# Attention scores: the 0.2-scaled neighbour row fetched by DMA instead of copied by ScalarE, and the second norm's Newton rounds on GpSimd

## Chip, cores and metric

One core of a Trainium2 chip runs the whole program as one launch. The metric is the device time of that core in microseconds (us). Before the change three timed runs gave 1209.2, 1209.85 and 1213.21 us; their median is 1209.85 us.

## The reference, cut to what matters

Four graphs of 512 nodes pass through two graph-attention layers (8 heads of 64 outputs), whose sum with x is normalised and sent through a mixture of experts. The change touches only the scores of attention and the reciprocal deviation of the second normalisation.

```python
e = attn_self[:, :, None] + attn_neigh[:, None, :]
e = jax.nn.leaky_relu(e, 0.2)
e = e + MASK_VAL * (1.0 - adj)[None, :, :]      # adj = layernorm(x), MASK_VAL = -1e10
alpha = jax.nn.softmax(e, axis=-1)
out = jnp.einsum('hnm,hmo->hno', alpha, feat) + b[:, None, :]
...
x = x + attention                               # two layers of it
x = x + ffn((x - m) / jnp.sqrt(v + eps))        # the second norm, then the experts
```

## The kernel before

**Tiles and units.** Attention is 8 units (graph, layer) in the order of `UNITS`: (0,0), (1,0), (0,1), (2,0), (1,1), (3,0), (2,1), (3,1). A unit has 32 tiles (8 heads of 4 row blocks), so there are 256 tiles, numbered r. A tile is 128 rows by 512 columns in f32. While unit u is computed, the terms and features of unit u+1 are prepared on the side; a layer-1 unit needs 48 more large matmuls for that than the 4 pairs of a layer-0 unit, in tiles 14 to 29 of the unit before it.

**The path of a tile.** The terms with minus signs lie as a column per row block (`scol`, already scaled) and as a row per head (`t_sb`, broadcast to 128 partitions by a DMA from the DRAM tensor `t_rows`). For each head ScalarE writes the row scaled by 0.2 into a PSUM bank (`slope_row`, L709, `t_ps`). VectorE makes z = min(t_ps + scol, t_sb) into PSUM (`slope_step`, L1021), adds the mask, writes the score into a slot of a ring in SBUF and takes its row minimum (`score_step`, L1032, a main instruction and a read of the accumulator). GpSimd turns that into minimum minus score in place (`from_max`, L501). TensorE transposes four blocks (L1426), ScalarE takes the exponential (L716), and TensorE multiplies with the features (`mix_step`, L1441). TensorE transposes two tiles ahead of the tile that it mixes. The ring has `RING` = 9 slots; VectorE may not score tile r before tile r-9 is transposed.

**Order on the engines.** Each engine has a fixed list and takes it in order. VectorE issues, for an even r, the slope steps of r and r+1, then score r, then side work, then score r+1, then side work. Its side work is a reciprocal every fourth tile (L1042), the ELU every eighth (L1055, two inputs in SBUF), the low parts of turned features (L1071), statistics (L983, L1077) and the second norm of graphs 0 to 2: statistics in tiles 14 to 17 of a unit behind a layer-1 unit, then `normal_deviation` in tile 18 (an inverse square root: a guess from bits in L1088 to L1090, then three Newton rounds of three 128x4 instructions, L1093 to L1095, each waiting for the one before), and four `normalize` (L1102) in tiles 23 to 26. GpSimd's side work, behind `from_max` of its tile, is the bias (L538), products and low parts (L510, L518, L566), masks (L542, L547) and the residual (L529). In ScalarE's list `slope_row` of a later head stands behind the exponential of a tile with r mod 4 = 3, and waits until VectorE has read the bank for the last time. SyncE issues `rows_out` (the terms of the next unit to DRAM) and `row_in` (one broadcast of 256 KB a head, two heads ahead).

**Behind attention** come the shared and the routed experts, from some 475 us to the end. There `normal_deviation` runs once more for graph 3 (`LAST`).

Of the kernel before, what the change touches and what calls it, by code (L numbers as in the profile page):

```python
# [5 lines left out]
def gat_then_experts(nc, x, ctxT, W0, as0, an0, b0, W1, as1, an1, b1, gateT, experts, out):  # L6
# [21 lines left out]
    RING = 9  # L28
# [36 lines left out]
    with ctx:  # L65
# [67 lines left out]
        t_rows = nc.dram_tensor("t_rows", [2, H, N], f32, kind="Internal").ap()  # L133
# [25 lines left out]
        with nc.sbuf_tensor("ring_far", [P, RING - 5, N], f32) as ring_far:  # L159
            pass  # L160
        ring = [ring_near[:, s, :] for s in range(5)] + [ring_far[:, s, :] for s in range(RING - 5)]
# [49 lines left out]
        sidx = sb("sidx", [P, 2], i32)  # L211
        sg = sb("sg", [P, I])
# [18 lines left out]

        LATE_AT, SOFTMAX_AT, COUNTS_AT, ENTERS_AT = 3, 8, 14, 19
# [7 lines left out]
        t_ps = f_ps[:, 2, :]  # L240
# [68 lines left out]
        inverse_ready = sem("inverse_ready")  # L309
        mask_step = sem("mask_step")  # L310
# [3 lines left out]
        slope_ready = sem("slope_ready")  # L314
# [58 lines left out]
        def _(sp):  # L373
# [23 lines left out]
            def rows_out(u):  # L397

                sp.wait_ge(prep_copied, first_step[u] + (1 if UNITS[u][1] == 0 else KC + 1))
                sp.dma_start(t_rows[u % 2], st_sb[H:2 * H, :]).then_inc(t_out, 16)  # L400
                sp.wait_ge(t_out, 16 * u + 16)

            def row_in(u, h):

                q = H * u + h
                if q >= 2:
                    sp.wait_ge(z_ready, NC * (q - 1))
                sp.dma_start(t_sb[:, q % 2, :], t_rows[u % 2, h, :].partition_broadcast(P)).then_inc(t_in[q % 2], 16)
# [66 lines left out]
        def _(pool):  # L475
# [85 lines left out]

            def first_split_low(n):

                p, a, b = SPLIT_COLS[n]
                pool.wait_ge(first_high, n + 1)
                low = nc.gpsimd.tensor_tensor(split[:, WL + a:WL + b], w_stage[:, a:b], split[:, a:b].bitcast(f32), ALU.subtract)  # L566
                if b == PIECES[p][1]:
                    low.then_inc(lo_ready, 1)
# [6 lines left out]
            for r in range(TILES + TAIL):  # L575
# [17 lines left out]
                if r % 2 == 0 and 0 <= n < len(SPLIT_COLS):  # L593
                    first_split_low(n)
                if r in (TILES, TILES + 1):
                    shared_x_low(r - TILES, r - TILES)
# [102 lines left out]
        def _(act):  # L699
# [4 lines left out]
            def slope_row(q):  # L704

                act.wait_ge(t_in[q % 2], 16 * (q // 2 + 1))
                if q >= 1:
                    act.wait_ge(z_ready, NC * q)
                nc.scalar.activation(t_ps, t_sb[:, q % 2, :], ACT.Copy, scale=SLOPE).then_inc(slope_ready, 1)  # L709
# [8 lines left out]
            def copy_terms(u):  # L718
# [3 lines left out]
                if u >= 1:  # L722
                    act.wait_ge(t_out, 16 * u)
# [60 lines left out]
            def prepare(u, at):  # L784
# [4 lines left out]
                if at == TERMS_AT:  # L789
                    copy_terms(u)  # L790
                if at == TURN_AT:
# [25 lines left out]
            copy_terms(0)  # L817
            copy_columns(0)
# [3 lines left out]
            slope_row(0)  # L822
            copy_features(0, 2)
            copy_features(0, 3)
            for r in range(TILES + TAIL):
                if r < TILES:
                    exp_step(r)
                if r == 0:
                    slope_row(1)
# [7 lines left out]
                if r % NC == 3 and (r + 5) // NC < TILES // NC:  # L837
                    slope_row((r + 5) // NC)
# [125 lines left out]
        def _(dve):  # L964
# [47 lines left out]
            def slope_step(r):  # L1012
# [4 lines left out]
                if c == 0:  # L1017
                    dve.wait_ge(slope_ready, q + 1)
                if r >= 2:
                    dve.wait_ge(e_ready, r - 1)  # L1020
                nc.vector.scalar_tensor_tensor(z_ps[:, r % 2, :], t_ps, scol[:, u % 2, c, h:h + 1], t_sb[:, q % 2, :],  # L1021
# [59 lines left out]
            def normal_deviation(g):  # L1081
# [8 lines left out]
                then(nc.vector.tensor_scalar(y.bitcast(i32), bits, -1.0, float(0x5f3759df), ALU.mult, ALU.add))  # L1090
# [6 lines left out]
            def normalize(g, c):  # L1097

                t = NC * g + c
                if c == 0:  # L1100
                    dve.wait_ge(x2_out[g], 16)
                nc.vector.tensor_scalar(x_sb[:, t, :], x_sb[:, t, :], mv[:, t, 0:1], rstd[:, t:t + 1],  # L1102
# [11 lines left out]
            NORM_FROM, NORM_WRITE = 14, 9  # L1114
# [660 lines left out]
```

## Time and profile before

| | |
|---|---|
| timed runs | 1209.2, 1209.85, 1213.21 us (median 1209.85) |
| profiled execution | 1213.92 us, of which 1212.2 us from its first to its last instruction |
| TensorE matmuls busy | 1156.7 us, 95% |
| TensorE weight loads busy | 1063.6 us, 88% |
| VectorE busy | 793.0 us, 65% |
| GpSimd busy | 655.0 us, 54% |
| ScalarE busy | 577.6 us, 48% |
| first slope step, last score of attention | 20.6 us, 463.9 us |

The shares are means over two stages with different limits: in attention VectorE and TensorE are both nearly full, behind it TensorE alone. The granted clock is a share of full speed: 1.0 is 2.4 GHz, 0.5 is 1.2 GHz. Times of instructions in the rows below are their own length; where one starts before the one ahead of it has ended, the distance of two starts is what a step costs the engine.

### The profile page before, as it was taken

How to read it: one execution, taken by the hardware profiler on the slowest of the kernel's cores; microseconds unless marked ns; L12 is line 12 of the kernel's file. 1: busy time of each engine (PE TensorE's matmuls, PEld its weight loads, DVE VectorE, ACT ScalarE, POOL GpSimd, SP SyncE). 2: the span in 40 equal slices, each digit the busy share in tenths (PEclk: the TensorE clock that was granted, in tenths of full speed). 3: DMA queues.
4: the chain of work that ended last, by engine and by line, in shares of the span. 5: the costliest groups of instructions: out<-in, count | busy, mean ns of one | idle time of the engine just before them, and what ended most of it. 6: DMA issues, size and time to landing. Idle time of an engine off the chain costs nothing.

```text
span 1212.2 us, 25980 instructions
## 1 busy us (share of the span) xinstructions
PE 1156.7 (95%) x7702; PEld 1063.6 (88%) x7703; DVE 793.0 (65%) x1682; ACT 577.6 (48%) x1301; POOL 655.0 (54%) x778
## 2 busy tenths in 40 slices
PE   4989999999999989999999999999999999999994
PEld 2978999899899989999998989999898998989873
DVE  6889699988988795209989265443555545555551
ACT  3666677577666677344333343322333333343431
POOL 3776567557464665335444544544555555555553
PEclk8889999999999988999999999999999999999998
DMA  7211121311221342412111375564656656566533
GB/s 226 89 44 42 31 70 47 109 42 45 72 74 42 110 144 72 181 18 27 18 18 18 73 197 118 118 147 71 157 143 151 151 143 159 144 151 151 144 70 61
DMA packets 50465, 117.87 MB, mean 97 GB/s; under 512 B 10768, under 2 KB 11792, under 8 KB 50384
## 3 DMA queue, kind: packets, MB, share of 16 engines
q0 software_dynamic: 18608, 42.74, 19.9%
q1 hardware_dynamic: 31776, 74.10, 18.5%
q8 instruction: 45, 0.74, 0.2%
q14 instruction: 36, 0.29, 0.1%
HBM read 84.97 MB, written 31.85 MB: 96 GB/s over the span
## 4 chain that ended last, share of the span: by engine, by line
PE 77%; DVE 10%; issue 5%; ACT 2%; POOL 2%; DVEq 1%; DMA 1%; ACTq 0%; SPq 0%; POOLq 0%
PE o_ps L1441 13%; PE o_ps L1610 8%; PE o_ps L1612 8%; PE o_ps L1611 8%; PE tr_ps L1426 7%; PE f_ps L1625 5%; PE f_ps L1627 5%; PE f_ps L1626 5%; PE f_ps L1637 2%; PE tr_ps L1597 2%; PE tr_ps L1610 2%; PE tr_ps L1612 2%; PE tr_ps L1611 2%; DVE ring_far L1032 1%; DVE f_ps L1021 1%
## 5 line engine op out<-in xcount | busy, mean ns | idle before, releaser
L1610 PE MATMUL o_ps<-split,xT_hi 128*128 (+1 forms) x696 | 232.2, 334 | 3.1 <-DVE xT_lo L1325 3.1
L1612 PE MATMUL o_ps<-split,xT_lo 128*128 (+1 forms) x696 | 224.6, 323 | 0.0
L1611 PE MATMUL o_ps<-split,xT_hi 128*128 (+1 forms) x696 | 224.5, 323 | 0.0
L652 POOL DMA_INDIRECT out_rows<-t_sb,sidx x71 | 120.5, 1698 | 170.3 <-DVE t_sb L1339 134.4
L1021 DVE SCALAR_TENSOR_TENSOR f_ps<-f_ps,scol,t_sb 128x512 f32<-128x512 f32 x256 | 180.9, 752 | 41.0 <-ACT f_ps L709 28.2
L716 ACT ACTIVATE attention<-tr_ps 128x512 f32<-128x512 f32 x256 | 153.0, 600 | 114.2 <-PE tr_ps L1426 112.7
L1321 DVE TENSOR_TENSOR hid<-sg,o_ps 128x352 f32<-128x352 f32 x71 | 36.9, 520 | 182.2 <-ACT sg L863 180.2
L1441 PEld LDWEIGHTS o_ps<-feat_even,attention 128*128 128x128 f32 x1024 | 132.5, 199 | 11.5 <-issue 8.8
L501 POOL TENSOR_SCALAR attention<-attention,mx 128x512 f32<-128x512 f32 x144 | 106.8, 746 | 65.4 <-DVE mx L1032 63.6
L1441 PEld LDWEIGHTS o_ps<-attention 128*128 128x128 f32 x1024 | 134.5, 200 | 5.2
L1610 PEld LDWEIGHTS o_ps<-split,xT_hi 128*128 128x128 f32 x696 | 130.8, 188 | 6.8 <-issue 6.8
L1441 PE MATMUL o_ps<-feat_even,attention 128*128 128x65 f32 x1024 | 134.8, 277 | 0.0
L1441 PE MATMUL o_ps<-attention 128*128 128x65 f32 x1024 | 134.2, 276 | 0.0
L1625 PE MATMUL f_ps<-split,hidT_hi 128*128 (+3 forms) x309 | 129.4, 419 | 4.4 <-DVE hidT_lo L1330 1.7
L1611 PEld LDWEIGHTS o_ps<-split,xT_hi 128*128 128x128 f32 x696 | 131.1, 188 | 0.0
L1612 PEld LDWEIGHTS o_ps<-split,xT_lo 128*128 128x128 f32 x696 | 130.8, 188 | 0.0
L863 ACT ACTIVATE sg<-o_ps 128x352 f32<-128x352 f32 x71 | 33.0, 464 | 199.8 <-PE o_ps L1612 199.8
L1626 PE MATMUL f_ps<-split,hidT_hi 128*128 (+3 forms) x309 | 122.1, 395 | 0.0
L1627 PE MATMUL f_ps<-split,hidT_lo 128*128 (+3 forms) x309 | 121.9, 395 | 0.0
L501 POOL TENSOR_SCALAR ring_far<-ring_far,mx 128x512 f32<-128x512 f32 x112 | 84.0, 753 | 69.7 <-DVE mx L1032 69.1
L1426 PE MATMUL tr_ps<-ident,attention 128*128 128x128 f32 x576 | 92.3, 285 | 11.7 <-POOL attention L501 11.7
L1339 DVE TENSOR_SCALAR t_sb<-f_ps,w_tab 128x512 f32<-128x512 f32 x71 | 53.1, 748 | 59.6 <-PE f_ps L1627 32.1
(257 smaller groups left out, 2448.3 us busy)
## 6 DMA issues: line engine op xcount, KB each, us to landing
w_stage<-in_experts SPq DMA_DIRECT2D x36, 704.0 KB, 5.5
t_sb<-t_rows SPq DMA_DIRECT2D x64, 256.0 KB, 3.2
w_stage<-in_experts SPq DMA_DIRECT2D x18, 768.0 KB, 6.4
x_sb<-in_x SPq DMA_DIRECT2D x4, 1024.0 KB, 7.8
out_rows<-x_sb SPq DMA_DIRECT2D x4, 1024.0 KB, 5.7
xn_rows<-x_sb SPq DMA_DIRECT2D x4, 1024.0 KB, 4.7
out_rows<-t_sb POOLq DMA_DIRECT2D x16, 256.0 KB, 4.0
out_rows<-t_sb,sidx POOLq DMA_INDIRECT x71, 4.9
```

Source lines behind the costliest of these rows:

```text
L501: nc.gpsimd.tensor_scalar(ring[r % RING], ring[r % RING], -1.0, mx[:, r % RING:r % RING + 1], ALU.mult, ALU.add).then_inc(shifted, 1)
L652: nc.gpsimd.indirect_dma_start(out, bass.IndirectOffsetOnAxis(ap=sidx[:, i:i + 1], axis=0), y_sb[:, i, :], None, bounds_check=T + PADS - 1 ...
L716: nc.scalar.activation(eT[:, r % RING_T, :, :], tr_ps[:, r % 2, :, :], ACT.Exp).then_inc(exp_ready, 1)
L1021: nc.vector.scalar_tensor_tensor(z_ps[:, r % 2, :], t_ps, scol[:, u % 2, c, h:h + 1], t_sb[:, q % 2, :], ALU.add, ALU.min).then_inc(z_read ...
L1426: last = nc.tensor.transpose(tr_ps[:, r % 2, m, :], ring[r % RING][:, m * P:(m + 1) * P], ident[:])
L1441: last = nc.tensor.matmul(mix_ps(q)[:, c, :], eT[:, r % RING_T, m, :], feats[u % 2][:, m, h, :], start=(m == 0), stop=(m == NC - 1))
L1610: nc.tensor.matmul(bank, xT_hi[:, i, k, :], hi, start=(k == 0), stop=False)
L1611: nc.tensor.matmul(bank, xT_hi[:, i, k, :], lo, start=False, stop=False)
L1612: last = nc.tensor.matmul(bank, xT_lo[:, i, k, :], hi, start=False, stop=(k == KC - 1))
L1625: nc.tensor.matmul(bank, hidT_hi[0:rows, c, :], hi, start=(first and c == 0), stop=False)
L1626: nc.tensor.matmul(bank, hidT_hi[0:rows, c, :], lo, start=False, stop=False)
L1627: last = nc.tensor.matmul(bank, hidT_lo[0:rows, c, :], hi, start=False, stop=(final and c == DC - 1))
```

## The change

- `slope_row` goes, with its 64 ScalarE copies into PSUM. In its place ScalarE makes, once a unit, a copy of the 16x512 terms scaled by 0.2 (`slope_terms`, into `st_slope`); SyncE sends both to DRAM and fetches both, with a second 256 KB broadcast a head into `t_slope` in SBUF.
- `slope_step` reads `t_slope` where it read the PSUM bank, and waits for the two DMAs of its head instead of ScalarE.
- `t_slope` takes two of the ring's slots: `RING` is 7.
- For graphs 0 to 2 VectorE stops `normal_deviation` behind the guess. GpSimd makes the three Newton rounds, four 128x4 instructions each, behind `from_max` of tiles 19, 20 and 21; `normalize` waits for the last of them in tile 23. Graph 3 keeps its rounds on VectorE.

```diff
@@
-    RING = 9
+    RING = 7
@@
-        with nc.sbuf_tensor("ring_far", [P, RING - 5, N], f32) as ring_far:
+        with nc.sbuf_tensor("ring_far", [P, RING - 5 + 2, N], f32) as ring_far:
             pass
+        t_slope = ring_far[:, RING - 5:RING - 3, :]
@@ SyncE
                 sp.wait_ge(prep_copied, first_step[u] + (1 if UNITS[u][1] == 0 else KC + 1))
-                sp.dma_start(t_rows[u % 2], st_sb[H:2 * H, :]).then_inc(t_out, 16)
-                sp.wait_ge(t_out, 16 * u + 16)
+                sp.dma_start(t_rows[u % 2, 0], st_sb[H:2 * H, :]).then_inc(t_out, 16)
+                sp.wait_ge(slope_terms_ready, u + 1)
+                sp.dma_start(t_rows[u % 2, 1], st_slope[H:2 * H, :]).then_inc(t_out, 16)
+                sp.wait_ge(t_out, 32 * u + 32)
@@ SyncE
                 if q >= 2:
                     sp.wait_ge(z_ready, NC * (q - 1))
-                sp.dma_start(t_sb[:, q % 2, :], t_rows[u % 2, h, :].partition_broadcast(P)).then_inc(t_in[q % 2], 16)
+                sp.dma_start(t_slope[:, q % 2, :], t_rows[u % 2, 1, h, :].partition_broadcast(P)).then_inc(t_in[q % 2], 16)
+                sp.dma_start(t_sb[:, q % 2, :], t_rows[u % 2, 0, h, :].partition_broadcast(P)).then_inc(t_in[q % 2], 16)
@@ GpSimd
+            def newton_round(g, n):
+
+                a, b = NC * g, NC * (g + 1)
+                v, w, y = newton[:, 0, a:b], newton[:, 1, a:b], rstd[:, a:b]
+                done = 12 * g + 4 * n
+                pool.wait_ge(guess_ready, g + 1)
+                if n >= 1:
+                    pool.wait_ge(newton_step, done)
+                nc.gpsimd.tensor_tensor(w, y, y, ALU.mult).then_inc(newton_step, 1)
+                pool.wait_ge(newton_step, done + 1)
+                nc.gpsimd.tensor_tensor(w, w, v, ALU.mult).then_inc(newton_step, 1)
+                pool.wait_ge(newton_step, done + 2)
+                nc.gpsimd.tensor_scalar(w, w, -0.5, 1.5, ALU.mult, ALU.add).then_inc(newton_step, 1)
+                pool.wait_ge(newton_step, done + 3)
+                nc.gpsimd.tensor_tensor(y, y, w, ALU.mult).then_inc(newton_step, 1)
@@ GpSimd, tile loop
+                for g in EARLY:
+                    n = r - R * (unit_of[g, 1] + 1) - NORM_FROM - NC - 1
+                    if 0 <= n < 3:
+                        newton_round(g, n)
@@ ScalarE
-            def slope_row(q):
-
-                act.wait_ge(t_in[q % 2], 16 * (q // 2 + 1))
-                if q >= 1:
-                    act.wait_ge(z_ready, NC * q)
-                nc.scalar.activation(t_ps, t_sb[:, q % 2, :], ACT.Copy, scale=SLOPE).then_inc(slope_ready, 1)
+            def slope_terms(u):
+
+                act.wait_ge(prep_copied, first_step[u] + (1 if UNITS[u][1] == 0 else KC + 1))
+                nc.scalar.activation(st_slope[:], st_sb[:], ACT.Copy, scale=SLOPE).then_inc(slope_terms_ready, 1)
@@ ScalarE, behind copy_terms of each unit
                     copy_terms(u)
+                    slope_terms(u)
@@ ScalarE, tile loop
-                if r % NC == 3 and (r + 5) // NC < TILES // NC:
-                    slope_row((r + 5) // NC)
@@ VectorE
                 if c == 0:
-                    dve.wait_ge(slope_ready, q + 1)
+                    dve.wait_ge(t_in[q % 2], 32 * (q // 2 + 1))
                 if r >= 2:
                     dve.wait_ge(e_ready, r - 1)
-                nc.vector.scalar_tensor_tensor(z_ps[:, r % 2, :], t_ps, scol[:, u % 2, c, h:h + 1], t_sb[:, q % 2, :],
+                nc.vector.scalar_tensor_tensor(z_ps[:, r % 2, :], t_slope[:, q % 2, :], scol[:, u % 2, c, h:h + 1], t_sb[:, q % 2, :],
                                                ALU.add, ALU.min).then_inc(z_ready, 1)
@@ VectorE, normal_deviation
-                then(nc.vector.tensor_scalar(y.bitcast(i32), bits, -1.0, float(0x5f3759df), ALU.mult, ALU.add))
+                guess = nc.vector.tensor_scalar(y.bitcast(i32), bits, -1.0, float(0x5f3759df), ALU.mult, ALU.add)
+                if g != LAST:
+                    guess.then_inc(guess_ready, 1)
+                    return
+                then(guess)
@@ VectorE, normalize
                     dve.wait_ge(x2_out[g], 16)
+                    if g != LAST:
+                        dve.wait_ge(newton_step, 12 * (g + 1))
```

## Rows read from the trace of the kernel before

**Rows 1.** Stretches of time: length; busy time (instructions) of each engine; clock; DMA.

```profile
81.20:139.60 58.40, 55.45 (x455) 51.41 (x454) 46.45 (x114) 38.45 (x89) 36.30 (x50) 1.00 0.17 46
139.60:188.60 49.00, 49.00 (x413) 45.38 (x412) 44.11 (x109) 36.83 (x87) 32.00 (x40) 1.00 0.22 57
...
407.80:463.90 56.10, 52.23 (x392) 51.44 (x390) 53.05 (x132) 39.70 (x94) 39.10 (x45) 0.82 0.41 146
sum 443.30, PE 426.98 PEld 397.49 DVE 396.99 ACT 304.74 POOL 282.47; mean PE 53.37 PEld 49.69 DVE 49.62 ACT 38.09 POOL 35.31
```

**Rows 2.** TensorE in order of time, feature matmuls beside the tiles, 1.98 us a tile.

```profile
125.25 0.60 PE L1426 MATMUL tr_ps<-ident,ring_far 128*128 128x128 f32 x4
...
127.23 0.61 PE L1426 MATMUL tr_ps<-ident,attention 128*128 128x128 f32 x4
```

**Rows 3.** TensorE in order of time, tiles alone.

```profile
299.78 0.61 PE L1426 MATMUL tr_ps<-ident,ring_far 128*128 128x128 f32 x4
...
301.07 0.61 PE L1426 MATMUL tr_ps<-ident,ring_far 128*128 128x128 f32 x4
```

**Rows 4.** Groups by line to 470 us: count, busy us, mean ns, idle before, who ended it.

```profile
L1021 DVE SCALAR_TENSOR_TENSOR f_ps<-f_ps,scol,t_sb 128x512 f32<-128x512 f32 x256 | 180.9, 752 | 41.0 <-ACT f_ps L709 28.2 <-ACT feat_even L752 6.6 <-ACT attention L752 6.1
...
L501 POOL TENSOR_SCALAR attention<-attention,mx 128x512 f32<-128x512 f32 x144 | 106.8, 746 | 65.4 <-DVE mx L1032 63.6
...
L709 ACT ACTIVATE f_ps<-t_sb 128x512 f32<-128x512 f32 x64 | 38.5, 601 | 15.5 <-DVE f_ps L1021 15.4
...
L538 POOL TENSOR_TENSOR feat_even<-feat_even,att_bc 128x512 f32<-128x512 f32 x16 | 20.3, 1268 | 27.9 <-ACT feat_even L752 27.9
```

**Rows 5.** VectorE in order of time (start us, length us) at a full beat.

```profile
253.63 0.68 DVE L1032 CUSTOM_DVE_ANT_0 ring_far<-f_ps,attention 128x512 f32<-128x512 f32 x1
...
254.85 1.41 DVE L1021 SCALAR_TENSOR_TENSOR f_ps<-f_ps,scol,t_sb 128x512 f32<-128x512 f32 x2
256.17 0.68 DVE L1032 CUSTOM_DVE_ANT_0 ring_far<-f_ps,attention 128x512 f32<-128x512 f32 x1
```

**Rows 6.** GpSimd in order of time at the same beat.

```profile
254.42 1.36 POOL L501 TENSOR_SCALAR ring_far<-ring_far,mx 128x512 f32<-128x512 f32 x2 [0.70 <-DVE mx L1032]
```

**Rows 7.** VectorE's ELU, then GpSimd beside it, in order of time.

```profile
249.04 0.66 DVE L1055 SCALAR_TENSOR_TENSOR attention<-neg,pos 128x512 f32<-128x512 f32 x1
...
249.13 1.14 POOL L501 TENSOR_SCALAR attention<-attention,mx 128x512 f32<-128x512 f32 x1 [1.18 <-DVE mx L1032]
```

**Rows 8.** ELU behind a GpSimd instruction under way, in order of time.

```profile
180.23 0.81 DVE L1055 SCALAR_TENSOR_TENSOR prod<-neg,prod 128x512 f32<-128x512 f32 x1
...
179.82 0.69 POOL L501 TENSOR_SCALAR ring_far<-ring_far,mx 128x512 f32<-128x512 f32 x1
```

**Rows 9.** Two such VectorE instructions in a row, GpSimd between, in order of time.

```profile
234.96 0.66 DVE L1055 SCALAR_TENSOR_TENSOR attention<-neg,prod 128x512 f32<-128x512 f32 x1
235.54 0.92 DVE L1102 TENSOR_SCALAR x_sb<-x_sb,mv,rstd 128x512 f32<-128x512 f32 x1
...
235.04 1.14 POOL L501 TENSOR_SCALAR ring_far<-ring_far,mx 128x512 f32<-128x512 f32 x1 [1.47 <-DVE mx L1032]
```

**Rows 10.** The same line of the normalisation with the engine free, in order of time.

```profile
452.09 0.55 DVE L1102 TENSOR_SCALAR x_sb<-x_sb,mv,rstd 128x512 f32<-128x512 f32 x1
```

**Rows 11.** The second norm of graph 2 on VectorE, in order of time.

```profile
442.18 0.16 DVE L1093 SCALAR_TENSOR_TENSOR newton<-rstd 128x4 f32<-128x4 f32 x1
...
443.95 0.69 DVE L1032 CUSTOM_DVE_ANT_0 attention<-f_ps,attention 128x512 f32<-128x512 f32 x1
```

**Rows 12.** TensorE at the same place.

```profile
445.49 1.12 PE L1426 MATMUL tr_ps<-ident,attention 128*128 128x128 f32 x4 [3.28 <-POOL attention L501]
```

**Rows 13.** A stretch behind it, columns as in the first group.

```profile
445.00:450.00 5.00, 4.51 (x22) 4.51 (x23) 5.00 (x14) 1.99 (x5) 4.79 (x7) 0.50 0.06 16
```

**Rows 14.** A small GpSimd instruction, in order of time.

```profile
3.23 0.13 POOL L493 IOTA token<- 128x16 f32 x1
```

**Rows 15.** DMA issues: count, KB each, median us from issue to landing.

```profile
t_sb<-t_rows SPq DMA_DIRECT2D x64, 256.0 KB, 3.2
```

More of the change, by code:

```diff
@@ L132, in gat_then_experts @@
         neg = sb("neg", [P, N])
-        t_rows = nc.dram_tensor("t_rows", [2, H, N], f32, kind="Internal").ap()
+        t_rows = nc.dram_tensor("t_rows", [2, 2, H, N], f32, kind="Internal").ap()
         with nc.sbuf_tensor("tri", [P, P], f32) as tri:
@@ L211, in gat_then_experts @@
         sidx = sb("sidx", [P, 2], i32)
+        with nc.sbuf_tensor("st_slope", [2 * H, N], f32) as st_slope:
+            pass
         sg = sb("sg", [P, I])
@@ L230, in graph_rows @@
             return rows[g * N:(g + 1) * N, :].rearrange("(c p) d -> p c d", p=P)
+        NORM_FROM, NORM_WRITE = 14, 9
         LATE_AT, SOFTMAX_AT, COUNTS_AT, ENTERS_AT = 3, 8, 14, 19
@@ L239, in gat_then_experts @@
         z_ps = f_ps[:, 0:2, :]
-        t_ps = f_ps[:, 2, :]
         prep_ps = f_ps[:, 3, :]
@@ L309, in gat_then_experts @@
         inverse_ready = sem("inverse_ready")
+        guess_ready = sem("guess_ready")
+        newton_step = sem("newton_step")
         mask_step = sem("mask_step")
@@ L313, in gat_then_experts @@
         bias_added = sem("bias_added")
-        slope_ready = sem("slope_ready")
+        slope_terms_ready = sem("slope_terms_ready")
         z_ready = sem("z_ready")
@@ L722, in copy_terms @@
                 if u >= 1:
-                    act.wait_ge(t_out, 16 * u)
+                    act.wait_ge(t_out, 32 * u)
                 nc.scalar.activation(st_sb[:], prep_ps[0:2 * H, :], ACT.Copy).then_inc(prep_copied, 1)
@@ L817, in _ @@
             copy_terms(0)
+            slope_terms(0)
             copy_columns(0)
@@ L821, in _ @@
             copy_features(0, 1)
-            slope_row(0)
             copy_features(0, 2)
@@ L827, in _ @@
                     exp_step(r)
-                if r == 0:
-                    slope_row(1)
                 u, at = (r - EVAC_LAG) // R + 1, (r - EVAC_LAG) % R
@@ L1112, in normal_step @@
                     normalize(g, n - NORM_WRITE)
-            NORM_FROM, NORM_WRITE = 14, 9
             for c in range(NC):
```

## Prediction

> **What bounds the kernel now.** I read the stretches of time first, unit by unit, then the groups by line, then the order of time on VectorE and GpSimd. The stretches [rows 1] show that attention has two engines near their limit: of 443.3 us between the first slope step and the last score VectorE is busy for 397.0 and TensorE for 427.0 (its matmul ends are modelled; its weight loads make 397.5). The reader should see that units differ. Beside feature matmuls a tile takes TensorE 127.23 - 125.25 = 1.98 us [rows 2], alone 301.07 - 299.78 = 1.29 us [rows 3]. So a unit that prepares a layer-1 unit (58.4 us) is TensorE's, with VectorE busy for only 46.5 of it; one that prepares a layer-0 unit (49.0 us) leaves VectorE 4.9 us idle [rows 1]. VectorE's full beat is two slope steps and two scores, from 253.63 to 256.17: 2.54 us for two tiles, 1.27 a tile [rows 5], just under TensorE's 1.29. With side work VectorE is the slower of the two wherever no features are made. VectorE's idle time (443.3 - 397.0 = 46 us) is nearly all ahead of L1021 (41.0 us), and ScalarE's slope row ends 28.2 of it [rows 4]; but most of that lies where TensorE has work in store. GpSimd is busy for 282 us of 443 [rows 1].
>
> Behind attention nothing changes: what is gained or lost at the end of attention is carried to the end of the kernel.
>
> **What goes from ScalarE.** 64 copies of 601 ns, 38.5 us [rows 4], on an engine that is busy for 305 of 443 us [rows 1]; in their place 8 copies of 16x512, of about the same length each. I cost it at nothing. The wait that ends in the slope row goes too; what is late next is the DMA pair or the ring. The two broadcasts of a head are issued two heads ahead, when VectorE has a head of at least 4 x 1.27 = 5.1 us before it. One lands in 3.2 us [rows 15]; two on one queue I put between 3.2 and 6.4 us, most likely near 4 to 5, so they are hidden, and more so at a longer beat. A landing at 6.4 us would cost at most 1.3 us a head. Ahead of the first tile one more issue and one more landing lie beside the first mask: 0 to 1 us. The second `rows_out` DMA holds the next `row_in` on SyncE for under 1 us a unit, with the same cover. **The ring** of 7 still lets VectorE stand 4 or 5 tiles ahead of what TensorE mixes; I cost it at nothing.
>
> **What the slope step becomes.** It now reads two tensors from SBUF instead of one from SBUF and one from PSUM. By itself that is cheaper: L1021 takes 752 ns [rows 4], the ELU, with the same operation and two inputs from SBUF, 660 ns [rows 7]. It starts the next instruction sooner too; taking the new step between the two (it still writes PSUM), a step without disturbance would save 0 to 0.09 us.
>
> But the ELU is also the one instruction of that kind that runs today, and the reader should look at what GpSimd does beside it. `from_max` takes 0.68 us where VectorE scores (two in 1.36 us, [rows 6]) and 1.14 us beside the ELU: it starts at 249.13, the ELU ends at 249.70, and it ends at 250.27, 0.57 us later [rows 7]. It stood still until VectorE was done. The other way round, an ELU that starts at 180.23 while `from_max` runs until 180.51 takes 0.81 us and ends 0.53 us behind it [rows 8]. And where VectorE has two such instructions in a row, GpSimd gets its turn between them: the ELU ends at 235.62, `from_max` at 236.18, and the normalisation that started at 235.54 ends only at 236.46, 0.92 us long [rows 9] where it takes 0.55 alone [rows 10]. Scores, with one input in SBUF and one in PSUM, do not do this. The Trainium skill states it as a rule (SBUF — State Buffer, "Who interferes with whom"): a VectorE instruction with two SBUF inputs contends with a GpSimd instruction that reads SBUF, and the later one waits for the whole of the other. By that rule, the trace agrees, and it speaks against this change.
>
> **The new beat.** Let S be the start of the first slope step of a pair, with VectorE full. `from_max` of the tile before last started 0.79 us behind the start of its score (253.63 to 254.42, [rows 5, 6]), which is 0.43 us before S, and holds until S + 0.25; the slope step ends 0.54 later, at S + 0.79. The `from_max` of the last tile waits for it and ends 0.57 later, at S + 1.36. The second slope step waits for that, and ends at S + 1.90, or 0.06 later because it writes PSUM, S + 1.96. The first score starts 0.09 us before that end, at S + 1.87, the next pair after two scores of 0.61 us, at S + 3.09. So the beat grows from 2.54 to 3.09 us, by 0.55 for two tiles. Bounds from rows: below, -0.17 (two savings of 0.085, no holding up), above 0.55 and more where other GpSimd work comes in. I take the upper, because each step of it is a row of the same two instructions.
>
> **The sum for VectorE.** 128 pairs x 0.55 = +70 us. A reciprocal or other side work between the two scores of a pair lets `from_max` end in time; about 63 reciprocals of 0.09 us and 31 ELUs save some 8 us: -8. Other GpSimd instructions (bias 1.27 us, [rows 4], products, masks, low parts, residual), about 90 by the program's list, take turns too. Behind an odd tile's `from_max` they fit while VectorE scores; behind an even tile's one they come between the slope steps and cost up to 0.55 us. Some 47 are of that kind: 0 to +26, and I take +13, as VectorE often has time there. The Newton rounds leave VectorE: 442.18 to 443.95 is 1.77 us [rows 11], three times: -5. So 397 + 70 - 8 + 13 - 5 = 467 us of need. Of the 46 us that VectorE was idle I keep 8 (unit starts, TensorE-bound stretches that the ring cannot bridge). 475 against 443.3 is +32 us to the last score. Behind it TensorE's tail gets a little shorter, since the slow clock of the last unit [rows 13] made it lag: -2, my choice. **+30 us**: 1213.9 becomes 1244 in a profiled execution; the median of the timed runs is 4.1 us lower, so 1209.85 + 30 = 1240.
>
> **The Newton rounds on GpSimd.** Twelve small instructions in three rounds for each of three graphs. The nearest row for a small one is 0.13 us [rows 14]; a full-width `from_max` of 0.69 us is the upper end. With the handover from one to the next a round is 0.6 to 2.8 us, likeliest 1. It queues ahead of `from_max` of tiles 20 to 22; VectorE's lead over TensorE covers that. The first use is in tile 23, two tiles (over 3 us) behind the start of the last round. I cost it at nothing; if a round takes over 2 us, VectorE waits a few us in each of the three units. The stall in the last unit gets shorter: TensorE waited 3.28 us [rows 12], and its clock was 1.2 GHz behind that (0.50 in the stretch of [rows 13], 0.82 over the unit in [rows 1]). If the clock now stays at 2.4 GHz, that gives a few us back; a VectorE-bound stretch hides most of it.
>
> **Rivals.** *The slope step doesn't hold GpSimd up* (because it writes PSUM, or two in a row keep GpSimd out without loss). Then VectorE needs 5 us less for Newton and up to 256 x 0.06 = 15 us less for the slope steps, the slope waits are gone, and TensorE becomes the bound: the stall of 3.3 us [rows 12] and the slow clock of the last unit, (1 - 0.82) x 56.1 = 10 us [rows 1], come back for the most part. 1209.85 - 11 = 1199. For it speaks only that no row shows such an instruction with its output in PSUM; against it, rows 7 to 9. The Trainium skill's cost table (VectorE: DVE Perf Modes, "The TRN2 errata"), with 58 fixed cycles for SBUF sources and 120 for PSUM, stands on this side: by an estimate from it the 256 steps would save 16 us in sum. The trace agrees in direction: 660 against 752 ns. Chance 0.11. *Half hidden*: the held-up time falls mostly into VectorE's old idle time of 46 us; the need is 397 + 35 - 5 = 427, within the old length, and the end moves by -3 to +12: about 1214. Chance 0.13. *Worse*: with GpSimd at its turns, TensorE starves in unit 0 and unit 7 (products, low parts), falls to 1.2 GHz more often, where tiles cost nearly twice, or broadcasts land late beside the 2 MB weight loads: +50 to +70, 1270. Chance 0.10. The forecast itself, +12 to +50: 0.66.
>
> **How the numbers follow.** The likeliest case gives 1240. Its own range is 1222 to 1260: VectorE's need without any GpSimd side work in the way (+11) to all of it and no idle time left over (+50). The range for 8 times in 10 takes in most of the half-hidden case: 1212 to 1262. About 0.3% (3.6 us) is what a measurement of this kernel can tell from no change. Faster by more than that: the first rival and a fifth of the second, 0.13; within: 0.05; slower: 0.82.
>
> **What the profile after would show.** (1) L1021 at two lengths, near 0.8 and 1.3 us, instead of 752 ns. (2) `from_max` with a mean well over 0.75 us, near 0.9. (3) The beat of two tiles at about 3.1 us where no features are made; units of 49 us at about 53. (4) VectorE waiting for a DMA of rows hardly at all, and not for ScalarE. (5) The last score at about 495 us. (6) GpSimd's small instructions at 0.1 to 0.3 us each. The prediction is wrong if L1021 takes 0.66 us throughout, or if the beat is longer but the units keep their length.

## The result, and the profile after

| | before | after |
|---|---|---|
| timed runs, median | 1210.21 us (4 runs, 1209.2 to 1213.21) | 1255.57 us (4 runs, 1253.95 to 1257.56) |
| ratio, 95% interval | | 1.0371 (1.0347 to 1.0396) |
| profiled execution, its span | 1213.92, 1212.2 us | 1254.88, 1253.2 us |
| first slope step to last score | 20.6 to 463.9 us | 21.5 to 509.1 us |
| VectorE busy and idle in it | 397.0, 46.3 us | 467.1, 20.5 us |
| GpSimd busy in it | 282.5 us | 353.7 us |
| last score to the end | 748.3 us | 744.1 us |

The kernel became slower by 3.7%, 45.4 us between the medians and 41.0 us between the two profiled spans. Attention, from the first slope step to the last score, grew by 44.3 us; the rest got 4.2 us shorter behind it and 0.9 us longer ahead of it.

Names and lines after the change: `slope_step` is L1044 (it was L1021), `score_step` L1055, `from_max` L509 (L501), the reciprocal L1065, the ELU L1078, the bias L546 (L538), the residual L537, the products L518, the mask L555, the Newton rounds on GpSimd L578 to L584, `normalize` L1131 (L1102), and the transposes L1454 (L1426).

Stretches of time of the kernel after, with the columns of [rows 1]: two units that prepare a layer-0 unit, the last unit, and the sum over all eight.

```profile
151.50:206.80 55.30, 53.84 (x449) 49.89 (x448) 53.54 (x109) 36.12 (x87) 40.39 (x39) 1.00 0.38 85
...
270.50:324.90 54.40, 51.38 (x421) 46.61 (x420) 54.39 (x107) 34.40 (x83) 39.98 (x39) 1.00 0.31 76
...
442.20:509.10 66.90, 60.88 (x459) 58.89 (x458) 62.53 (x125) 40.61 (x96) 51.96 (x59) 0.85 0.46 151
sum 487.60, PE 447.43 PEld 414.87 DVE 467.06 ACT 281.30 POOL 353.74; mean PE 55.93 PEld 51.86 DVE 58.38 ACT 35.16 POOL 44.22
```

Beside [rows 1] the reader sees the limiter change hands: in the second of these VectorE (the third busy time) is busy for 54.39 of 54.40 us, while TensorE waits. The unit that took 49.0 us takes 55.30.

The groups by line, with the columns of [rows 4]:

```profile
L1044 DVE SCALAR_TENSOR_TENSOR f_ps<-ring_far,scol,t_sb 128x512 f32<-128x512 f32 x256 | 253.4, 1033 | 3.1 <-issue 1.7 <-DMA t_sb<-t_rows 1.2
...
L509 POOL TENSOR_SCALAR attention<-attention,mx 128x512 f32<-128x512 f32 x184 | 168.1, 918 | 79.8 <-DVE mx L1055 76.7
```

The slope step went from 752 to 1033 ns: (1033 - 752) x 256 = 71.9 us, which is nearly the whole growth of VectorE's busy time (467.1 - 397.0 = 70.1 us). The idle time before it fell from 41.0 to 3.1 us. `from_max` went from 746 to 918 ns in the group shown, and to 922 ns over all 256.

VectorE in order of time, at a full beat (beside [rows 5]):

```profile
284.54 1.85 DVE L1044 SCALAR_TENSOR_TENSOR f_ps<-ring_far,scol,t_sb 128x512 f32<-128x512 f32 x2
286.30 0.68 DVE L1055 CUSTOM_DVE_ANT_0 attention<-f_ps,attention 128x512 f32<-128x512 f32 x1
...
287.52 1.90 DVE L1044 SCALAR_TENSOR_TENSOR f_ps<-ring_far,scol,t_sb 128x512 f32<-128x512 f32 x2
289.34 0.68 DVE L1055 CUSTOM_DVE_ANT_0 ring_far<-f_ps,attention 128x512 f32<-128x512 f32 x1
```

GpSimd in order of time beside it (beside [rows 6]):

```profile
284.04 1.81 POOL L509 TENSOR_SCALAR attention<-attention,mx 128x512 f32<-128x512 f32 x2 [1.25 <-DVE mx L1055]
287.09 1.79 POOL L509 TENSOR_SCALAR attention<-attention,mx 128x512 f32<-128x512 f32 x2 [1.24 <-DVE mx L1055]
```

Two slope steps took 1.41 us and now take 1.85 or 1.90; two `from_max` took 1.36 and take 1.8. VectorE loses 0.44 to 0.49 us per pair and GpSimd about as much, at the same place. The beat from 284.54 to 287.52 is 2.98 us for two tiles, against 2.54.

GpSimd's other instructions hold a slope step up for longer. VectorE, then GpSimd, in order of time:

```profile
253.90 2.77 DVE L1044 SCALAR_TENSOR_TENSOR f_ps<-ring_far,scol,t_sb 128x512 f32<-128x512 f32 x2
```

```profile
253.66 1.35 POOL L546 TENSOR_TENSOR feat_even<-feat_even,att_bc 128x512 f32<-128x512 f32 x1
255.00 1.13 POOL L509 TENSOR_SCALAR attention<-attention,mx 128x512 f32<-128x512 f32 x1
```

The first of these two slope steps stands behind a bias and the second behind a `from_max`: the pair takes 2.77 us, 1.36 more than undisturbed.

What VectorE waited for in attention (line, whom, us in total, times, longest):

```profile
DVE x_sb L1131 <- POOL rstd L584: 5.7, 3, 3.5
DVE rec L1065 <- PE o_ps L1469: 5.0, 6, 1.7
DVE attention L1055 <- POOL attention L555: 4.8, 1, 4.8
DVE split L1094 <- ACT split L765: 1.9, 1, 1.9
DVE f_ps L1044 <- issue: 1.7, 2, 0.9
DVE f_ps L1044 <- DMA t_sb<-t_rows: 1.2, 1, 1.2
```

That is nearly all of the 20.5 us of idle time. 5.7 of it comes from the other half of the change: three normalisations stand waiting for the Newton rounds on GpSimd. The 4.8 us for a mask at the start of the second unit were 3.1 us before.

GpSimd at the second norm of graph 0, in order of time:

```profile
247.37 0.63 POOL L578 TENSOR_TENSOR newton<-rstd 128x4 f32<-128x4 f32 x1
248.08 0.20 POOL L580 TENSOR_TENSOR newton<-newton 128x4 f32<-128x4 f32 x1
248.37 0.20 POOL L582 TENSOR_SCALAR newton<-newton 128x4 f32<-128x4 f32 x1
248.65 0.20 POOL L584 TENSOR_TENSOR rstd<-rstd,newton 128x4 f32<-128x4 f32 x1
...
249.48 0.62 POOL L578 TENSOR_TENSOR newton<-rstd 128x4 f32<-128x4 f32 x1
250.19 0.59 POOL L580 TENSOR_TENSOR newton<-newton 128x4 f32<-128x4 f32 x1
```

A small instruction takes 0.20 us, or 0.6 where a slope step holds it up, which is the same holding up on a small scale. A round takes 1.5 us here (247.37 to 248.85), and the next, held twice, 1.9.

What TensorE waited for, after:

```profile
PE tr_ps L1454 <- POOL attention L509: 24.0, 21, 4.1
PE tr_ps L1454 <- POOL ring_far L509: 8.2, 9, 1.9
PE f_ps L1486 <- DVE split L1094: 7.6, 6, 1.7
```

and before:

```profile
PE tr_ps L1426 <- POOL attention L501: 11.7, 11, 3.3
PE f_ps L1458 <- DVE split L1071: 2.8, 4, 0.9
PE tr_ps L1426 <- POOL ring_far L501: 1.2, 2, 0.6
```

The waits for `from_max` and the low parts went from 15.7 to 39.8 us.

### The profile page after: what moved, and what is told of

It reads as the page before. It is cut to its first block, busy times and chain, and to the rows that moved or that the text cites. A ratio compares the mean times of both kernels' runs of the same rounds, so it can differ in the third digit from the quotient of the medians.

```text
span 1253.2 us, 25953 instructions
## 1 busy us (share of the span) xinstructions
PE 1174.6 (94%) x7702; PEld 1078.3 (86%) x7703; DVE 863.8 (69%) x1655; ACT 553.4 (44%) x1245; POOL 724.9 (58%) x814
## 4 chain that ended last, share of the span: by engine, by line
PE 68%; DVE 11%; issue 8%; POOL 6%; ACT 2%; DMA 2%; DVEq 1%; SPq 0%; ACTq 0%; POOLq 0%
PE o_ps L1469 10%; PE o_ps L1638 8%; PE o_ps L1639 7%; PE o_ps L1640 7%; PE tr_ps L1454 6%; PE f_ps L1653 5%; PE f_ps L1655 5%; PE f_ps L1654 5%; DVE attention L1055 3%; PE f_ps L1665 2%; DVE f_ps L1044 2%; PE tr_ps L1625 2%; POOL attention L509 2%; PE tr_ps L1638 2%; PE tr_ps L1639 2%
## 5 line engine op out<-in xcount | busy, mean ns | idle before, releaser
L1044 DVE SCALAR_TENSOR_TENSOR f_ps<-ring_far,scol,t_sb 128x512 f32<-128x512 f32 x256 | 253.4, 1033 | 3.1 <-issue 1.7
L509 POOL TENSOR_SCALAR attention<-attention,mx 128x512 f32<-128x512 f32 x184 | 168.1, 918 | 79.8 <-DVE mx L1055 76.7
L1469 PEld LDWEIGHTS o_ps<-feat_even,attention 128*128 128x128 f32 x1024 | 138.4, 207 | 12.1 <-issue 8.3
L1454 PE MATMUL tr_ps<-ident,attention 128*128 128x128 f32 x736 | 120.0, 288 | 24.2 <-POOL attention L509 24.0
L1469 PE MATMUL o_ps<-feat_even,attention 128*128 128x65 f32 x1024 | 140.5, 284 | 1.1 <-POOL feat_even L546 0.9
L1454 PEld LDWEIGHTS tr_ps<-ident,attention 128*128 128x128 f32 x736 | 91.7, 160 | 28.6 <-POOL attention L509 28.4
L1055 DVE CUSTOM_DVE_ANT_0 attention<-f_ps,attention 128x512 f32<-128x512 f32 x140 | 93.1, 676 | 4.8 <-POOL attention L555 4.8
```

Of the source, the lines that this page charges most:

```text
L509: nc.gpsimd.tensor_scalar(ring[r % RING], ring[r % RING], -1.0, mx[:, r % RING:r % RING + 1], ALU.mult, ALU.add).then_inc(shifted, 1)
L1044: nc.vector.scalar_tensor_tensor(z_ps[:, r % 2, :], t_slope[:, q % 2, :], scol[:, u % 2, c, h:h + 1], t_sb[:, q % 2, :], ALU.add, ALU.min) ...
L1055: nc.vector.tensor_tensor_reduce(out=ring[slot], in0=z_ps[:, r % 2, :], in1=masks[UNITS[u][0]][:, c, :], scale=1.0, scalar=3.0e38, op0=ALU ...
L1454: last = nc.tensor.transpose(tr_ps[:, r % 2, m, :], ring[r % RING][:, m * P:(m + 1) * P], ident[:])
L1469: last = nc.tensor.matmul(mix_ps(q)[:, c, :], eT[:, r % RING_T, m, :], feats[u % 2][:, m, h, :], start=(m == 0), stop=(m == NC - 1))
```

## Experiments

**Theory:** the second SBUF input of the slope step can't be read while a GpSimd instruction reads SBUF. The two hold each other up, and everything else in the change comes to nothing. **Rivals:** the time comes from the doubled DMAs, the shorter ring or the Newton rounds; or what is shared is not reading; or the loss is a threshold effect that half the dose would mostly hide.

### The slope step reads a PSUM bank that is filled once

The kernel after, with one input moved. Ring, DMAs and Newton rounds stay as changed. ScalarE fills the bank once, with the row of the first head, so this kernel leaves out the right row for all other heads.

```diff
+            act.wait_ge(t_in[0], 32)
+            nc.scalar.activation(t_ps, t_slope[:, 0, :], ACT.Copy).then_inc(slope_ready, 1)
...
-                nc.vector.scalar_tensor_tensor(z_ps[:, r % 2, :], t_slope[:, q % 2, :], scol[:, u % 2, c, h:h + 1], t_sb[:, q % 2, :],
+                nc.vector.scalar_tensor_tensor(z_ps[:, r % 2, :], t_ps, scol[:, u % 2, c, h:h + 1], t_sb[:, q % 2, :],
```

> The changed kernel with its doubled row DMAs, its ring of 7 and its Newton rounds on GpSimd, but the slope step reads its first tensor from a PSUM bank that ScalarE fills once, ahead of the first tile, and never again (so all heads but the first use a wrong 0.2-scaled row; this part of the scores is left out). Theory 1, the two SBUF inputs hold GpSimd up and are held up: slope steps back at 0.75 us, from_max at a mean of 0.75 us, two tiles in 2.54 us, last score at 455 to 465 us, whole kernel 1200 to 1212 us. Theory 2, the extra DMA traffic, late rows or the smaller ring cost the time: all of them are still there, so the last score stays near 509 us and the kernel at 1250 to 1260 us.

Measured: 1209.03 us (10 runs), ratio to the kernel before 1.0008 (0.999 to 1.0026). The groups by line and the waits of VectorE in this kernel (`slope_step` is L1050, the reciprocal L1071):

```profile
L1050 DVE SCALAR_TENSOR_TENSOR f_ps<-f_ps,scol,t_sb 128x512 f32<-128x512 f32 x256 | 180.5, 750 | 7.6 <-issue 3.4 <-DMA t_sb<-t_rows 2.6 <-ACT f_ps L853 1.5
```

```profile
DVE rec L1071 <- PE o_ps L1475: 24.0, 20, 2.6
```

The whole loss goes with one operand. What is left of the change (the ring of 7, twice the broadcasts, the later first row, the Newton rounds, and no copies by ScalarE) comes to nothing that can be measured; this run alone can't tell a small cost in it from a small gain. The second reading is as useful: ScalarE's 64 copies and the 28.2 us of waits for them are gone here, and the kernel is no faster. VectorE now idles 24.0 us on TensorE's products in their place.

### ScalarE writes the row into SBUF

The kernel before, with its row copied by ScalarE as ever, but into SBUF (ring of 7, no second DMA, Newton rounds on VectorE).

```diff
-                nc.scalar.activation(t_ps, t_sb[:, q % 2, :], ACT.Copy, scale=SLOPE).then_inc(slope_ready, 1)
+                nc.scalar.activation(t_slope[:, q % 2, :], t_sb[:, q % 2, :], ACT.Copy, scale=SLOPE).then_inc(slope_ready, 1)
...
-                nc.vector.scalar_tensor_tensor(z_ps[:, r % 2, :], t_ps, scol[:, u % 2, c, h:h + 1], t_sb[:, q % 2, :],
+                nc.vector.scalar_tensor_tensor(z_ps[:, r % 2, :], t_slope[:, q % 2, :], scol[:, u % 2, c, h:h + 1], t_sb[:, q % 2, :],
```

> The kernel before, with its Newton rounds on VectorE and one row DMA a head, but ScalarE writes the scaled row of a head to SBUF instead of PSUM, two buffers taken from the ring, which has 7 slots. Theory 1 (two SBUF inputs): slope steps alternate between 0.75 and 1.18 us, two tiles in 3.0 us, last score 500 to 515 us, kernel 1245 to 1262 us. Theory 2 (DMA traffic or late rows): no extra DMA here, so 1208 to 1218 us.

Measured: 1262.02 us (4 runs), ratio 1.0433 (1.0415 to 1.045); the last score ends at 517.0 us, VectorE is busy for 473.9 us of attention.

```profile
L1022 DVE SCALAR_TENSOR_TENSOR f_ps<-ring_far,scol,t_sb 128x512 f32<-128x512 f32 x256 | 258.0, 1051 | 11.9 <-ACT ring_far L710 9.1 <-ACT feat_even L753 1.3 <-ACT attention L753 0.8
```

The same slope step at 1051 ns without any DMA of rows. Together with the experiment before, this shows that the loss needs the second SBUF input and that this input is enough for it, whoever writes the row. This form is 7.4 us slower than the kernel of the next section (1254.6 us), which fetches the row by DMA and has its Newton rounds on VectorE too. ScalarE's copies are still waited for here (9.1 us), so with VectorE as the limiter the fetch by DMA is worth a little.

### The Newton rounds: taken back, and alone

First the kernel after with the rounds on VectorE again, then the kernel before with only the rounds moved.

```diff
# taken back
-                if g != LAST:
-                    guess.then_inc(guess_ready, 1)
-                    return
...
-                    if g != LAST:
-                        dve.wait_ge(newton_step, 12 * (g + 1))
```

> The changed kernel with the three Newton rounds of graphs 0 to 2 back on VectorE. Theory 1, the rounds on GpSimd are worth about nothing: VectorE does 5.3 us more work and loses the 5.7 us in which its normalisation waited for GpSimd: 1252 to 1259 us, no difference to be measured. Theory 2, the rounds on GpSimd delay from_max and starve TensorE, above all in the last unit, where VectorE waited 3.5 us: 1245 to 1251 us without them. Theory 3, they help even here: 1259 to 1263 us without them.

Measured: 1254.6 us (4 runs), ratio 1.0376 (1.0358 to 1.0393), which the change's 1.0371 can't be told from. In the profile VectorE is busy for 7.1 us more (474.2) and idle for 2.9 less (17.6); that execution took 1259.1 us, 4.5 above the median of its kernel, so a part of the 7.1 us is its own.

> The kernel before with this part of the change alone: the Newton rounds of graphs 0 to 2 on GpSimd behind from_max of tiles 19, 20 and 21; slope row, ring and DMAs as before. Theory 1: a round takes 0.9 us when VectorE leaves GpSimd's reads alone, the normalisation does not wait, and in the last unit TensorE's stall of 3.3 us shrinks by 1.8 us, with the clock perhaps at 2.4 GHz throughout: 1200 to 1208 us. Theory 2: the rounds delay GpSimd's from_max by as much as VectorE gains, 1208 to 1214 us.

Measured: 1210.51 us (10 runs), ratio 1.001 (0.9997 to 1.0024). No difference that this can tell. In the last unit TensorE's wait for `from_max` is 1.42 us where [rows 12] has 3.28, and VectorE waits for the rounds instead; in order of time:

```profile
449.57 0.84 DVE L1131 TENSOR_SCALAR x_sb<-x_sb,mv,rstd 128x512 f32<-128x512 f32 x1 [2.31 <-POOL rstd L579]
```

So the move is worth nothing that can be measured either way. VectorE saves its nine small instructions a graph and waits for GpSimd's twelve.

### Half the heads

Every second head reads the row from SBUF, the others from the PSUM bank filled once (and so, but for the first head, not their own row).

```diff
-                nc.vector.scalar_tensor_tensor(z_ps[:, r % 2, :], t_slope[:, q % 2, :], scol[:, u % 2, c, h:h + 1], t_sb[:, q % 2, :],
+                nc.vector.scalar_tensor_tensor(z_ps[:, r % 2, :], t_slope[:, q % 2, :] if h % 2 else t_ps, scol[:, u % 2, c, h:h + 1], t_sb[:, q % 2, :],
```

> As the kernel whose slope step reads a PSUM bank filled once, but only for every other head; the other heads read the SBUF row as the changed kernel does (half of the heads use a wrong 0.2-scaled row; that part of the scores is left out). It is half the dose of the two-SBUF-input step: 64 pairs of tiles at 3.0 us instead of 2.54 us. Theory 1, VectorE's beat adds to its need and only what passes TensorE's own time shows: VectorE needs about 394 + 64 x 0.45 = 423 us, under TensorE's 430 or so, so the first half costs less than the second: 1216 to 1228 us. Theory 2, each step costs its own time on the path: half of the 46 us, 1230 to 1235 us.

Measured: 1231.91 us (4 runs), ratio 1.0181 (1.0163 to 1.02), as the second theory had it. The groups by line, then attention as one stretch with the columns of [rows 1]:

```profile
L1050 DVE SCALAR_TENSOR_TENSOR f_ps<-ring_far,scol,t_sb 128x512 f32<-128x512 f32 x128 | 129.2, 1052 | 0.0
...
L1050 DVE SCALAR_TENSOR_TENSOR f_ps<-f_ps,scol,t_sb 128x512 f32<-128x512 f32 x128 | 90.1, 748 | 4.3 <-issue 2.0 <-ACT f_ps L853 1.6 <-DMA t_sb<-t_rows 0.5
```

```profile
22.20:484.50 462.30, 436.31 (x3423) 404.43 (x3424) 433.19 (x952) 282.57 (x655) 323.19 (x379) 0.94 0.38 107
```

Both kinds stand in one kernel: 1052 and 748 ns. Half the dose costs 22 us, half of the full loss of 45. VectorE's busy time grew by 36 us and its idle time shrank from 46 to 29: 17 us of the growth went into idle time, and attention became 19 us longer. For the full change it was 70 us of growth, 26 into idle time and 44 longer. So idle time took in 48% of the first half and 37% of the whole, and at neither dose all of it: a need of 433 us, still under the old length of 443, already costs 22 us. Where my "half hidden" rival let a need of 427 us move the end by at most 12, it falls here. That the idle time lies in the wrong stretches (beside feature matmuls) would explain it, but no run tests that.

### GpSimd only writes

In the kernel after, `from_max` is replaced by a memset of the same tile, so the scores are thrown away. The experts then get other tokens, and only attention is to be read.

```diff
-                nc.gpsimd.tensor_scalar(ring[r % RING], ring[r % RING], -1.0, mx[:, r % RING:r % RING + 1],
-                                        ALU.mult, ALU.add).then_inc(shifted, 1)
+                nc.gpsimd.memset(ring[r % RING], 0.0).then_inc(shifted, 1)
```

> The changed kernel, but from_max on GpSimd is a memset of the ring slot: it writes SBUF and reads nothing (the scores are thrown away, so attention averages and the experts get other tokens; only the attention stage is to be read). Theory 1, it is the read side that is shared: slope steps at 0.75 us except beside GpSimd's remaining reading instructions, two tiles in 2.5 us, last score at 455 to 470 us. Theory 2, any GpSimd access of SBUF collides with such a step: slope steps still alternate with 1.1 us, last score at 490 us or later.

Measured: the last score ends at 479.3 us, between what the two theories had said (455 to 470, and 490 or later). The slope step (L1043) has a mean of 920 ns. VectorE at a beat in order of time, then GpSimd:

```profile
286.91 1.41 DVE L1043 SCALAR_TENSOR_TENSOR f_ps<-ring_far,scol,t_sb 128x512 f32<-128x512 f32 x2
```

```profile
286.43 1.13 POOL L509 MEMSET attention<- 128x512 f32 x2 [1.22 <-DVE mx L1054]
```

The second memset overlaps the first slope step and neither is lengthened: two slope steps are back at 1.41 us. It is reading that is shared, not writing. The 43 us that remain, (920 - 752) x 256, lie in some 50 slope steps, and inside each of them one of the GpSimd instructions that still read SBUF ended (bias, residual, products, low parts, masks); the memsets lengthened none. It is more than the 28 us that these instructions cost in the kernel after (next experiment), so the shares of two kinds of instruction can't simply be taken off one another.

### Another order: slope step and score in turn

In the kernel after, VectorE takes slope step r+1, score r, slope step r+2 and so on, with three banks for z in place of two, so that no two slope steps stand in a row.

```diff
-                    if r % 2 == 0:
+                    if r == 0:
                         slope_step(r)
+                    if r + 1 < TILES:
                         slope_step(r + 1)
                     score_step(r)
```

> The changed kernel with another order on VectorE: slope step of tile r+1, score of tile r, and so on in turn, with three PSUM banks for z instead of two. Theory 1, GpSimd's turn costs VectorE time because it falls between two slope steps in a row: from_max then waits for one slope step and runs beside a score, which does not touch the shared read side. Two tiles take 2.5 to 2.7 us where GpSimd has no side work, slope steps have a mean of 0.8 us, from_max one of 1.1 us; with side work 1215 to 1235 us. Theory 2, the sum of both engines' read time is what counts, whatever the order: 1250 to 1258 us.

Measured: 1245.31 us (4 runs), ratio 1.0297 (1.0279 to 1.0316), which neither expectation held. VectorE and GpSimd in order of time:

```profile
284.09 0.75 DVE L1044 SCALAR_TENSOR_TENSOR f_ps<-ring_far,scol,t_sb 128x512 f32<-128x512 f32 x1
284.76 0.68 DVE L1055 CUSTOM_DVE_ANT_0 attention<-f_ps,attention 128x512 f32<-128x512 f32 x1
...
289.26 0.75 DVE L1044 SCALAR_TENSOR_TENSOR f_ps<-ring_far,scol,t_sb 128x512 f32<-128x512 f32 x1
```

```profile
284.27 6.29 POOL L509 TENSOR_SCALAR attention<-attention,mx 128x512 f32<-128x512 f32 x5
```

Where GpSimd has only `from_max`, the new order works: four tiles from 284.09 to 289.26, 1.29 a tile with a reciprocal in it, every slope step at 0.72 to 0.75. GpSimd bears all of the waiting (five in 6.29 us, 1.26 each) and has room for it. But a GpSimd instruction with two full inputs takes some 1.2 us alone, longer than the 0.68 us of one score. The slope step's mean is 966 ns, (966 - 752) x 256 = 55 us in all. Going through the trace by which GpSimd instruction ended inside each lengthened slope step, I count 20.5 us behind the bias, 11.7 behind the residual and 14.8 behind `from_max`; in the kernel after it was 43.5 us behind `from_max` and 28.4 behind all the others. That split is worked out from ends and starts and is not an experiment of its own.

The same order with the Newton rounds back on VectorE:

> The alternate order with the Newton rounds back on VectorE. Theory 1: with GpSimd's turns now cheap, GpSimd is the fuller engine in the last unit and the rounds are better on VectorE: 0 to 5 us less than with them on GpSimd. Theory 2: the rounds make no difference in either place: within 3 us of it.

Measured: 1247.68 us (4 runs), ratio 1.0312 (1.0291 to 1.0334). The intervals of the two overlap; the rounds decide nothing here either.

### Two kernels with the low parts on odd tiles

One wait in the last unit has a cause of the same kind. In the kernel before, the shift of `normal_deviation` (L1089, 128x4) lies beside a GpSimd split of low parts (L566). VectorE in order of time, then GpSimd:

```profile
440.73 1.21 DVE L1089 TENSOR_SCALAR newton<-newton 128x4 int32<-128x4 int32 x1
```

```profile
440.64 1.28 POOL L566 TENSOR_TENSOR split<-w_stage,split 128x512 fp32r<-128x512 f32 x1
```

Two kernels move those splits to odd tiles: the kernel before with that alone, and the same with the Newton rounds on GpSimd besides.

```diff
-                if r % 2 == 0 and 0 <= n < len(SPLIT_COLS):
+                if r % 2 == 1 and 0 <= n < len(SPLIT_COLS):
                     first_split_low(n)
```

> The kernel before with one thing moved: GpSimd's splits of the attention's low parts (first_split_low) in the last unit stand on odd tiles of the ring and no longer on even ones, so that none of them runs beside the second norm's shift (normal_deviation) in tile 18. In the run with the Newton rounds alone on GpSimd that shift took 1.21 us beside a split of low parts, where it takes about 0.2 us by itself. Theory: the shift is back at 0.2 us, the one long wait of TensorE in the last unit (3.28 us before) falls to about 2.2 us, and TensorE's clock drops for a shorter stretch or not at all behind it: 1203 to 1209 us against about 1210. Rival: the splits now stand beside VectorE's other side work of the odd tiles and delay GpSimd's from_max there by some 0.5 us each, which gives the microsecond back: within 2 us of before, with the shift short all the same.

Measured: 1209.32 us (12 runs), ratio 0.9998 (0.9984 to 1.0011). VectorE, then TensorE, in order of time:

```profile
438.31 0.17 DVE L1089 TENSOR_SCALAR newton<-newton 128x4 int32<-128x4 int32 x1
```

```profile
442.03 0.66 PE L1426 MATMUL tr_ps<-ident,attention 128*128 128x128 f32 x4 [2.23 <-POOL attention L501]
...
445.17 1.12 PE L1426 MATMUL tr_ps<-ident,attention 128*128 128x128 f32 x4 [1.20 <-POOL attention L501]
```

The shift is back at 0.17 us, as both had said. The time is the rival's: the one wait of 3.28 us became 2.23 and 1.20, because the next `from_max` now stands behind a residual and a split in one tile.

> The kernel before with both: the low parts' splits on odd tiles, and the three Newton rounds of the second norm on GpSimd (scores read from PSUM by VectorE as before). With the rounds away from VectorE the wait of TensorE was 1.42 us in place of 3.28 us, with a shift of 1.21 us still in the chain. Theory: with a shift of 0.2 us the wait falls to about 0.5 us and TensorE keeps 2.4 GHz in the last unit, where 20.5 us of it ran at the lower clock before: 1200 to 1206 us, faster than both kernels. Rival: the last unit is held by VectorE and the ring of scores and not by that wait, as the Newton rounds alone already moved the wait and not the time (1210.5 against 1208.9): within 2 us of before.

Measured: 1208.39 us (11 runs), ratio 0.9993 (0.9983 to 1.0002): no difference that this can tell, and again within the rival's 2 us. TensorE's wait is 2.64 us, not 0.5, and VectorE waits 3.53 us for the rounds. No version tried here is faster than the kernel before.

## Why the prediction was right, and where it was off

The forecast was 1240 us with a range of 1212 to 1262 and 0.82 on slower; it was 1255.57. Sign, mechanism and place were as argued. The size was 16 us short: 11 us of it in the spans (41 against 30), and 4.4 in how the profiled executions stand to the medians.

**The beat.** Step by step, at S = 287.52: the second `from_max` ends at 288.88, S + 1.36 as worked out; the second slope step ends at 289.42, S + 1.90 as worked out. Then I had added 0.06 us because the slope step writes PSUM. No row had shown that term, and it did not come: the score starts at S + 1.82, not S + 1.87, which makes a beat of 3.04 us. In the beat from 284.54 the pair takes 1.85 us and the beat is 2.98, where 3.09 was said. The rule of the Trainium skill (SBUF — State Buffer, "Who interferes with whom"), which spoke against the change, names this holding up; the trace agrees, as the 0.57 and 0.54 us that I had put for the later of the two give the ends of this pair. The cost table of the Trainium skill on the other side (VectorE: DVE Perf Modes, "The TRN2 errata") has fewer fixed cycles for SBUF sources. The measurement differs and decides: where nothing disturbs them two steps take 1.41 us from SBUF as from PSUM.

**VectorE's need.** 467 us was forecast, 467.1 measured, and that is luck: two terms were off by about as much in opposite directions. I had put 70 - 8 = 62 us on `from_max` and 13 on GpSimd's other work. By the count above it was 43.5 and 28.4. The first was too high because not all 128 pairs are held up by `from_max`, but some 105, by about 0.4 us each and not 0.55. The second was too low in its bound as well (0 to 26): I had let each such instruction cost up to 0.55 us, and some 44 slope steps behind them lost 0.64 on average and up to 1.0, as the pair at 253.90 shows. "As VectorE often has time there" did not hold either, with VectorE the limiter.

**The idle time that stays** is the term that was mis-sized in the sum: I kept 8 us, and it was 20.5, so the length was 487.6 us in place of 475. Of the 12.5 us, 5.7 are normalisations that wait for the Newton rounds, and 4.8 are the mask of the second unit, whose wait of 3.1 us in the kernel before I should have carried over. Waits with a cause of their own stayed here when the engine got busier.

**From there to the total:** +44.3 in attention, +0.9 before it (the forecast said 0 to 1), -4.2 in the tail (-2): +41.0 between the profiled spans, against +30. The other 4.4 us of the 45.4 between the medians are how the two profiled executions stand to theirs: 3.7 above in the kernel before, 0.7 below in the kernel after.

**The range.** Its upper end, +50, doesn't follow from the words beside it: all of the other GpSimd work and no idle time left give 397 + 70 - 8 + 26 - 5 = 480 us, which is +37. Attention measured +44.3 and the medians +45.4, so the result lies inside by room that no term accounts for, and that is partly luck.

**The Newton rounds at nothing** was right on balance (ratio 1.001 alone), though not because they were hidden: what VectorE saves it waits. A round undisturbed is 1.0 us, as put; beside slope steps 1.5 to 1.9.

**Hidden transfers, ring, copies at nothing** held as a sum (1.0008). The two broadcasts land in 3.7 and 4.5 us, where 4 to 5 was put, and VectorE waits 1.2 us for them, once, at the start.

**The signs.** Right: two lengths of L1044 (0.75 and about 1.15 to 1.2 us within the pairs shown, where 0.8 and 1.3 were said; a third length, near 1.7 us behind a bias, was not foreseen), `from_max` near 0.9 (0.922), no waits for ScalarE's row, small instructions at 0.20 us undisturbed. Too low: units of 49 us at 53 (55.3), the last score at 495 (509.1).

**Rivals.** "No contention" was priced at 1199. The PSUM experiment is close to that case (slope steps at 750 ns and not the 690 that this rival allowed), and it gives 1209: the slope waits and the stall didn't come back as time, so this rival was priced some 10 us too low. "Half hidden" fell with the half dose.

## What to carry to other kernels

Before moving an operand of a VectorE instruction from PSUM to SBUF, count its SBUF inputs: with the second one it and the GpSimd instructions that read SBUF take turns. Here that cost VectorE 0.44 us or more in most pairs of slope steps, and the kernel 45 us. A wait that one engine ends can be slack that another would end next, as the 28.2 us of waits for ScalarE were; take the wait away by a cheap stand-in (a bank filled once) before building the real thing. Idle time of an engine elsewhere is no allowance either: 46 us of it took in only 17 of the first 36 us. When an engine becomes the limiter, list its old idle time by cause, and keep every wait that has a cause of its own.

## What the runs showed of the hardware that was not expected

- Two VectorE instructions in a row with two SBUF inputs let one GpSimd instruction in between them in the beats shown, so a pair and its two `from_max` end in turn (from 284.04 to 286.39 us; undisturbed a slope step takes 0.75 us and a `from_max` 0.69). With a score between slope steps the same GpSimd work bears the whole delay (1.26 us each) and VectorE none.
- A GpSimd memset (525 ns for 128x512) runs beside such a slope step with neither lengthened.
- A 128x4 shift on VectorE took 1.21 us beside a GpSimd instruction of 1.28 us, and 0.17 us without: it ended with the other instruction (441.94 and 441.92 us), whose length and not its own set the cost. The Trainium skill has a tensor_scalar among the operations that may take the pair of ports shared with GpSimd (SBUF — State Buffer, "Who interferes with whom"); the trace agrees, 1.21 against 0.17 us.
- GpSimd's 128x4 instructions take 0.20 us and start 0.28 us apart when each waits for the one before. VectorE's take 0.16 and start 0.20 apart.
